# Experts' rows split into two f16 parts before they are turned

**Profiler page.** The page is one execution under the profiler, slowest core; times in us unless marked ns, Lnnn a source line. Parts: engine busy times, 40 slices in busy tenths (PEclk is TensorE's granted clock), DMA queues, the critical chain, the costliest instruction groups (busy, mean ns, idle before and its releaser), DMA issues.

```text
span 610.9 us, 26528 instructions
## 1 busy us (share of the span) xinstructions
PE 514.9 (84%) x9552; PEld 454.2 (74%) x9553; DVE 464.6 (76%) x1401; ACT 415.8 (68%) x1090; POOL 336.4 (55%) x494
## 2 busy tenths in 40 slices
PE   5598998578998988899888989730999999999994
PEld 4598896457777767677776767520999999999993
DVE  4776967458898888899898988654677878788782
ACT  4455653359788888698888989520677777777772
POOL 2669765024788878688878788871122322323222
PEclk9988997579999999899999999955799999999998
DMA  8624123233334433333334433003122222222210
GB/s 205 167 48 79 30 35 81 59 74 76 77 75 94 95 91 68 86 89 83 83 86 94 94 91 81 19 25 97 34 71 71 60 71 56 69 67 58 65 50 2
DMA packets 96409, 45.17 MB, mean 74 GB/s; under 512 B 70012, under 2 KB 90790, under 8 KB 96314
## 3 DMA queue, kind: packets, MB, share of 16 engines
q1 hardware_dynamic: 87444, 35.02, 25.7%
q0 software_dynamic: 8032, 8.38, 4.6%
q10 hardware_dynamic: 838, 0.48, 0.3%
HBM read 28.02 MB, written 12.66 MB: 67 GB/s over the span
## 4 chain that ended last, share of the span: by engine, by line
PE 59%; POOL 12%; issue 9%; DVE 9%; ACT 6%; DMA 2%; ACTq 1%; SPq 0%; POOLq 0%; DVEq 0%
PE bank L1885 11%; PE bank L1646 6%; PE bank L1771 5%; PE bank L1758 4%; PE bank L1761 3%; ACT pa L1017 3%; PE bank L1863 3%; PE bank L1864 3%; PE bank L1865 3%; PE bank L1868 3%; PE bank L1867 3%; PE bank L1558 2%; PE bank L1588 2%; PE bank L1654 2%; POOL otl L872 2%
## 5 line engine op out<-in xcount | busy, mean ns | idle before, releaser
L883 POOL DMA_INDIRECT out<-res,r x49 | 48.3, 985 | 140.0 <-DVE res L1502 136.6
L1017 ACT ACTIVATE pa<-bank,seen_now 119x468 f32<-119x468 f32 x128 | 83.2, 650 | 43.1 <-PE bank L1646 41.0
L1090 ACT ACTIVATE hf<-bank,b1T 128x128 f32<-128x128 f32 x294 | 81.4, 376 | 33.6 <-PE bank L1868 33.6
L1204 DVE TENSOR_REDUCE mxa<-bank 119x3 bf16<-119x468 f32 x128 | 81.4, 636 | 11.7 <-PE bank L1659 11.1
L1646 PE MATMUL bank<-moving,tabst 32*64 32x156 f16 (+1 forms) x768 | 69.8, 236 | 22.1 <-ACT pa L1017 10.4
L1646 PEld LDWEIGHTS bank<-moving,tabst 32*64 32x64 f16 (+1 forms) x768 | 43.1, 104 | 41.1 <-issue 28.8
L1885 PE MATMUL bank<-w_hi,hh 128*128 x294 | 72.3, 246 | 0.2 <-DVE hl L1495 0.2
L1495 DVE TENSOR_TENSOR hl<-hf,hh 128x384 f16<-128x384 f32 x98 | 54.6, 559 | 23.3 <-ACT hh L1095 21.4
L1885 PE MATMUL bank<-w_lo,hh 128*128 x294 | 72.3, 246 | 0.0
L1885 PE MATMUL bank<-w_hi,hl 128*128 x294 | 72.3, 246 | 0.0
L1646 PE MATMUL bank<-q,tabmv 32*55 32x156 f16 (+1 forms) x768 | 68.7, 232 | 0.0
(11 more groups left out here) (274 smaller groups left out, 2054.1 us busy)
## 6 DMA issues: line engine op xcount, KB each, us to landing
wstage<-in_L_ffn_W SPq DMA_DIRECT2D x32, 192.0 KB
r<-routed SPq DMA_DIRECT2D x49, 96.5 KB, 1.9
wstage<-in_L_ffn_W SPq DMA_DIRECT2D x16, 288.0 KB, 4.0
xi<-in_x SPq DMA_DIRECT2D x6, 576.0 KB, 11.6
moving<-ptm SPq DMA_DIRECT2D x32, 83.2 KB
vimg<-vt SPq DMA_DIRECT2D x12, 219.4 KB, 2.6
tok<-txtd SPq DMA_DIRECT2D x32, 59.5 KB
v<-vimg SPq DMA_DIRECT2D x64, 27.8 KB
```

Of the source, the lines that this page charges most:

```text
L1017: act.activation(pa[a.slot(2)][j][:], bank[4][0:NAT, 0:HG * SK], ACT.Exp, scale=float(D) ** -0.5 / QK_SCALE ** 2, bias=gone).then_inc(exp_ ...
L1090: last = act.activation(hf[s][:, fc, :], bank[2 + 2 * s + c][:, m * P:(m + 1) * P], ACT.Gelu, bias=b1T[:, bass.ds(ex * FC + fc, 1)], scale ...
L1204: dve.tensor_reduce(mxa[f.slot(2)][0:NAT, :, 32 * j + DH], bank[3 if f.c < EARLY else 7][0:NAT, 0:HG * SK].rearrange("p (g n) -> p g n", g ...
```

**Old kernel.**

| what | before |
|---|---|
| median of three runs | 619.06 us |
| the profiled execution's own time | 612.72 us |
| span of that execution | 610.9 us |
| busy: PE / DVE / ACT / POOL | 84% / 76% / 68% / 55% |
| load of the tiles (`r<-routed`) | 49 x 96.5 KB, in two transfers each |
| the slices from 427 us on, PE busy | 9 of 10 tenths or more |

**Task.**

```python
h = h + ffn(layernorm(h))            # 32 x 165 rows of 192

def ffn(x):                          # 8 experts, 192 -> 768 -> 192
    probs = softmax(x @ Ws + bs)
    routes, prob_max = argmax(probs), max(probs)
    hid = gelu(einsum('td,edf->etf', x, W1) + b1)
    y = einsum('etf,efd->etd', hid, W2) + b2
    return y[routes] * prob_max
```

**Modification.** The normalized rows `xe` (192 columns now, not 256) are split before they are turned: ScalarE rounds them to f16 (`xs`, first 192 columns), VectorE subtracts what was rounded and writes the remainders behind (64 columns, then 128). TensorE turns the three blocks of 128 columns by three f16 products with an f16 identity, two into bank 0 and one into bank 1. ScalarE takes bank 0 to `xeh` as before; VectorE copies bank 1 to `xel` and no longer subtracts there. ScalarE rounds tile t + 1 within step t, after `xeh` of tile t and ahead of the Gelus of tile t - 1. The rows are loaded by one transfer, not two.

```diff
-R_X, R_RSTD, R_PROB, R_ID = 1, 257, 258, 259
+R_X, R_RSTD, R_PROB, R_ID = 1, 193, 194, 195
...
+        ident_h = sb("ident_h", [P, P], F16)
...
-        R = [sb(f"r{i}", [P, ROW + D - P]) for i in range(RS)]
-        xe = [sb(f"xe{i}", [P, 2 * P]) for i in range(2)]
+        R = [sb(f"r{i}", [P, ROW]) for i in range(RS)]
+        xe = [sb(f"xe{i}", [P, D]) for i in range(2)]
+        xs = [sb(f"xs{i}", [P, 3 * P], F16) for i in range(2)]
...
-                    sp.dma_start(R[t.slot(RS)][:, 0:D + 1], routed[bass.ds(row, P), 0:D + 1]).then_inc(r_in[t.slot(RS)], 16)
-                    sp.dma_start(R[t.slot(RS)][:, D + 1:], routed[bass.ds(row, P), P + 1:ROW]).then_inc(r_in[t.slot(RS)], 16)
+                    sp.dma_start(R[t.slot(RS)][:], routed[bass.ds(row, P), :]).then_inc(r_in[t.slot(RS)], 16)
 
             expert_steps(sp, estep)
 
...
 
             expert_of = expert_reader(act)
 
+            def round_rows(n):
+
+                e_norm.wait(act, n)
+                e_T.wait(act, n.plus(-2))
+                act.activation(xs[n.slot(2)][:, 0:D], xe[n.slot(2)][:], ACT.Copy).then_inc(e_round.sem, 1)
+
             def estep(t, h, y):
                 if t.exists(NT):
                     e_T.wait(act, t)
                     e_h.wait(act, t.plus(-2))
                     act.activation(xeh[t.slot(2)][:], bank[0][:, 0:2 * P].rearrange("p (k n) -> p k n", k=2),
                                    ACT.Copy).then_inc(e_hi.sem, 1)
+                if t.plus(1).exists(NT):
+                    round_rows(t.plus(1))
                 if h.exists(NT):
                     s = h.slot(2)
                     ex = expert_of(t, h)
...
                     act.activation(hh[s][:, 3:, :], hf[s][:, 3:, :], ACT.Copy).then_inc(e_hh2.sem, 1)
 
             act.wait_ge(words_ready, 1)
+            round_rows(Turn(0))
             expert_steps(act, estep)
 
 
...
                 if j == 1:
                     dve.tensor_scalar(neg_id[:], ident, -1.0 / MAX_SCALE, None, ALU.mult)
                     dve.tensor_scalar(sel[:], ident, con[:, K_K2M:K_K2M + 1], None, ALU.mult)
+                    dve.tensor_copy(ident_h[:], ident)
                     dve.tensor_copy(tri[:], con[:, K_TRI:K_TRI + P]).then_inc(const_ready, 1)
                 if j == 2:
                     dve.wait_ge(late_ready, 1)
...
             def normalize(n):
 
                 s = n.slot(RS)
-                dve.wait_ge(r_in[s], n.of(RS) * 32 + 32)
-                e_T.wait(dve, n.plus(-2))
-                dve.tensor_scalar(xe[n.slot(2)][:], R[s][:, R_X:R_X + 2 * P], R[s][:, 0:1],
+                dve.wait_ge(r_in[s], n.of(RS) * 16 + 16)
+                e_round.wait(dve, n.plus(-2))
+                e_rest.wait(dve, n.plus(-2))
+                dve.tensor_scalar(xe[n.slot(2)][:], R[s][:, R_X:R_X + D], R[s][:, 0:1],
                                   R[s][:, R_RSTD:R_RSTD + 1], ALU.add, ALU.mult).then_inc(e_norm.sem, 1)
+
+            def rest_of_rows(n):
+
+                s = n.slot(2)
+                e_round.wait(dve, n)
+                dve.tensor_tensor(xs[s][:, D:2 * P], xe[s][:, P:D], xs[s][:, P:D], ALU.subtract)
+                dve.tensor_tensor(xs[s][:, 2 * P:], xe[s][:, 0:P], xs[s][:, 0:P], ALU.subtract).then_inc(e_rest.sem, 1)
 
             def estep(t, h, y):
                 if t.exists(NT):
-                    e_hi.wait(dve, t)
+                    e_T.wait(dve, t)
                     e_h.wait(dve, t.plus(-2))
-                    dve.tensor_tensor(xel[t.slot(2)][:], bank[0][:, 0:P], xeh[t.slot(2)][:, 0, :], ALU.subtract)
-                    dve.tensor_tensor(xeh[t.slot(2)][64:P, 1, :], bank[0][64:P, P:2 * P], xeh[t.slot(2)][64:P, 1, :],
-                                      ALU.subtract).then_inc(e_lo.sem, 1)
+                    dve.tensor_copy(xel[t.slot(2)][:], bank[1][:, 0:P]).then_inc(e_lo.sem, 1)
                 if t.plus(1).exists(NT):
                     normalize(t.plus(1))
+                    rest_of_rows(t.plus(1))
                 if h.exists(NT):
                     s = h.slot(2)
                     for c in range(2):
...
                                              op0=ALU.mult, op1=ALU.add).then_inc(e_res.sem, 1)
 
             normalize(Turn(0))
+            rest_of_rows(Turn(0))
             expert_steps(dve, estep)
 
 
...
 
             def estep(t, h, y):
                 if t.exists(NT):
-                    e_norm.wait(pe, t)
+                    e_rest.wait(pe, t)
+                    e_hi.wait(pe, t.plus(-1))
                     e_lo.wait(pe, t.plus(-1))
-                    for k in range(2):
-                        last = pe.transpose(bank[0][:, k * P:(k + 1) * P], xe[t.slot(2)][:, k * P:(k + 1) * P], ident)
+                    for k in range(3):
+                        last = pe.matmul(bank[k // 2][:, k % 2 * P:(k % 2 + 1) * P], xs[t.slot(2)][:, k * P:(k + 1) * P], ident_h[:],
+                                         start=True, stop=True)
                     last.then_inc(e_T.sem, 1)
                 if h.exists(NT):
                     s = h.slot(2)
+                    e_hi.wait(pe, h)
                     e_lo.wait(pe, h)
                     ex = expert_of(t, h)
                     e_gelu.wait(pe, h.plus(-2))
```

More of the change, by code:

```diff
@@ L443, in build @@
         r_in = [sem(f"r_in{i}") for i in range(RS)]
-        e_norm, e_T, e_hi, e_lo = ev("e_norm"), ev("e_T"), ev("e_hi"), ev("e_lo")
+        e_norm, e_round, e_rest, e_T, e_hi, e_lo = (ev("e_norm"), ev("e_round"), ev("e_rest"), ev("e_T"), ev("e_hi"),
+                                                    ev("e_lo"))
         e_h = ev("e_h", 2)
```

**Effect.** Change in run time: +4.9%.

| what | after |
|---|---|
| median | 646.09 us (644.79 to 648.46), against 617.77 us for the kernel before |
| ratio to the kernel before | 1.049, 95% interval 1.043 to 1.055: slower |
| the profiled execution's own time | 644.95 us |
| span of that execution | 643.1 us |
| busy: PE / DVE / ACT / POOL | 81% / 72% / 66% / 53% |

The kernel is 28.3 us slower by the medians; the two profiled executions lie 643.1 - 610.9 = 32.2 us apart. The first two lines give, for the kernel before and then for the changed one, every `res` of the experts' stage: count, shortest, median and longest duration in ns, and the start of the first and the last.

The account below looks back on a forecast made before the run. The prediction took a ring of waits between ScalarE and VectorE as the bound, 4.36 us per tile against 3.46. Over about 48 turns 43 us, plus about 1 for the first tile, TensorE's saving lost: 662 us, between 648 and 677.

Parts of the forecast that it names:

- TensorE sets the pace before, and its saving is lost: Experts' stage: TensorE busy all 90 us; cheaper turning saves at most 0.18 us a tile, 9 us, lost in new waits.
- Both other engines have room by busy time: Experts' stage: despite changed work, VectorE and ScalarE both stay below 3.4 us a tile by busy time.
- ScalarE's rounding and VectorE's normalization close a ring: Rounding ahead of Gelus waits for normalization, queued behind `hl` and `res`; `hl` waits for `hh` after Gelus: one turn per tile.
- The ring's length, 4.36 us a turn, 0.90 us more than before: Gelus to `res` 2.94, to normalization 0.63, normalization 0.33, hand-over 0.13, rounding 0.33: 4.36 us against 3.46.
- The sum: Whole kernel: ring and first tile added, TensorE's saving lost, 662 us, between 648 and 677.
- the 43 us for the ring: Experts' stage: 0.90 us more per turn over about 48 turns.
- the 44 us of the terms: Added time: 43 us for the ring's turns and about 1 us for the first tile.
- The first tile's longer way, about 1 us: At the first tile: its longer way adds about 1 us, once.

**Why the prediction was wrong in its size and right in its mechanism.**

**The main cause.** The change made the kernel slower by 28.3 us (646.09 against 617.77, ratio 1.049) because it closed a ring of waits between ScalarE and VectorE. ScalarE rounds the next tile ahead of its Gelus; the rounding waits for VectorE's normalization; that stands in VectorE's queue behind the previous tile's last remainder and residual; the remainder waits for ScalarE's rounded Gelus. One turn takes about 4.07 us per tile, where TensorE alone needed 3.46. Shown by experiments: with only the normalization moved up by half a step the kernel took 619.8 us (1.008); with a second, useless normalization on the ring it took 657.9 us (1.070), and with the same operation off the ring 646.7 us (1.053).

**TensorE sets the pace before, and its saving is lost.** Held. Before, TensorE was busy through all of a 90 us stretch; in the changed kernel it is busy for 79.7 of 90 us. The saving was priced too high, though: the prediction allowed up to 0.18 us a tile for the cheaper turning. The two f32 turnings occupy TensorE for 0.22 us (502.95 until the next product at 503.17), since matmuls overlap and the 0.38 us of their row is no cost; with the normalization moved up, so that TensorE did not wait, the three f16 products occupy it for 0.17 us (503.09 to 503.26). The saving is 0.05 us a tile, about 2.4 us in all.

**Both other engines have room by busy time.** Held, and it does not help: in the changed kernel VectorE is busy for 57.8 and ScalarE for 59.1 of 90 us, and TensorE waits all the same.

**ScalarE's rounding and VectorE's normalization close a ring.** Held, in the order that the prediction named: Gelus, `hh`, `hl`, `res`, normalization, rounding and Gelus follow one another in the timeline with no gap over 0.14 us. ScalarE stands 1.27 us before the rounding at 510.79, although TensorE has worked on the inputs of the Gelus behind it since 507.95 and has started the last product for them at 509.57. The Trainium skill, in "PSUM — Partial Sum Buffer", section "Engine vs sequencer instructions", calls the queues of ScalarE and VectorE "strict FIFO"; the 1.27 us agree with it.

**The ring's length, 4.36 us a turn, 0.90 us more than before.** This is the step that failed: the ring was there, but its length was sized too long. Four of six turns take 4.06 or 4.07 us, 0.61 more than before. From `res` to the normalization it is 0.53 us, not 0.63: copying `xel` lets the next operation start after 0.20 us, not the 0.32 taken over from the subtractions. From the start of the normalization to the rounding it is 0.40, not 0.46: the normalization of 192 columns took 0.37, not 0.33, but the hand-over to the rounding 0.03, not the 0.13 read between `hh` and `hl`. The rounding took 0.32 (0.33 predicted). From the Gelus to `res` it is 2.82 to 2.90, not 2.94.

Nothing was forecast for the loop's edge, where one interval in six takes about 4.85 us, against about 3.65 before. That error went the other way, by luck: 48 turns of 0.61 us would make 29 us, the seven edges add about 4, and the last three intervals, together 0.7 us shorter than before instead of 1.8 longer, take off 2.5. Measured, the 48 intervals grew by 31.6 us, not 43.

**The sum.** The prediction of 662 us, range 648 to 677, lay 16 us above the measured 646.09. About 11 us of that are the 43 us for the ring, which were 31.6. Most of the rest is the base: 662 less the 44 us of the terms leaves 618, near the median of 619.06 us, while the execution whose rows were used had run in 612.72 us.

**The first tile's longer way, about 1 us.** Held in its size: from the first normalization to the first turning it is 1.44 us (423.45 to 424.89), against 0.56 before (424.67 to 425.23), so 0.88 us more. It did not delay the turning, since the rows came about 1.2 us earlier: their transfer starts 0.7 us earlier (421.47, not 422.14), and it is one transfer instead of two. What the single transfer gives by itself was not tried.

**What to carry to other kernels.**

When an operation is put into an in-order engine's queue, follow its wait through the other engine's queue until it comes back: if the ring closes within one iteration, its length is a lower bound on the iteration, however idle the engines are by their busy time. Opening one ring can close another: with the rounding moved behind the Gelus the kernel took 652.9 us, because TensorE's turning stood ahead of the first layer; with the turning moved behind the first layer too, 622.8 us. Work a ring out from the distances between starts, separately for each kind of operation and each hand-over, and count the loop's edge: on the ring it cost about 0.8 us in one interval of six (4.85 against 4.07), in the kernel before 0.2.

**What the runs showed of the hardware.**

A block of 128 x 128 turned in f32 holds TensorE for 0.11 us (two in 0.22), one turned as an f16 product for about 0.055 (three in 0.17). Turning in f32 was thus already cheap, and three f16 products instead of two f32 turnings saved only 0.05 us. The Trainium skill, in "TensorE: Matmul & The Clock Gate", section "Terms", says that the transpose mode is four times faster for f32; no run here shows it, as none turned the same f32 block both ways.

A hand-over between the same two engines was not always the same: 0.13 us from the end of ScalarE's `hh` to the start of VectorE's `hl`, but 0.03 us from VectorE's normalization to ScalarE's rounding and 0.04 us from that rounding back to VectorE's remainders (510.79 + 0.36 to 511.19), all by the starts and ends in the timelines. So it is not the direction that makes the difference; what does was not tested.
